# A second attention: folded queries rounded with the rotated ones, and ScalarE's context work placed after a tile's first cast

### What is the reference?

```python
q_c = _linear(q_c_lat, u_q_w, u_q_b).reshape(b, s, H, Dh)
q_r = _linear(q_c_lat, qr_w, qr_b).reshape(b, s, H, Dr)
q_r = _rope(q_r.transpose(0, 2, 1, 3)).transpose(0, 2, 1, 3)
...
q = jnp.concatenate([q_c, q_r], axis=-1)
k = jnp.concatenate([k_c, k_r], axis=-1)
scores = jnp.einsum('bqhd,bkhd->bhqk', q, k) * scale
probs = jax.nn.softmax(scores, axis=-1)
ctx = jnp.einsum('bhqk,bkhd->bqhd', probs, v).reshape(b, s, H * Dh)
return _linear(ctx, out_w, out_b)
```

### What was edited?

From the second head on, ScalarE writes the folded rows into the latent rows of `whole`, unrounded, beside the rotated rows that GpSimd adds up. One rounding by ScalarE and one subtraction by GpSimd then serve all 128 rows, and VectorE's `rest` is gone from the loop. The first head keeps its own subtraction. GpSimd no longer copies the bias to `beta_h`. ScalarE's `normalise` and `take_output` stand after `high(n, 0)`.

```diff
         def place_weights(head):
-            done = 9 * head
+            done = 8 * head
...
                 before = piece if head else piece - 5
                 if before > 0 or head:
-                    if rested_by(head, before):
-                        pe.wait_ge(rested, rested_by(head, before))
+                    if folded_by(head, before):
+                        if head:
+                            pe.wait_ge(folded, folded_by(head, before))
+                        else:
+                            pe.wait_ge(rested, folded_by(head, before))
                     pe.wait_ge(rotated, rotated_by(head, before))
...
                 if head and i == 0 and g == 0:
                     pe.wait_ge(rests_done, sums(head + 1, 0))
-                    pe.wait_ge(rested, 4 * (head + 1))
...
-            def rest(head, piece):
-                slot = q_slot(head, piece // 3)
-                dve.wait_ge(folded, 4 * head + piece // 3 + 1)
-                dve.scalar_tensor_tensor(out=q_lo[latent, slot, :], in0=piece_bank(head, piece)[latent, :], scalar=beta_h[latent, 0:1],
-                                         in1=q_hi[latent, slot, :].bitcast(F32), op0=ALU.add,
-                                         op1=ALU.subtract).then_inc(rested, 1)
+            def rest_first_fold(j):
+                dve.wait_ge(folded, j + 1)
+                dve.scalar_tensor_tensor(out=q_lo[latent, j, :], in0=piece_bank(0, 3 * j + 2)[latent, :],
+                                         scalar=beta[latent, 0:1], in1=q_hi[latent, j, :].bitcast(F32),
+                                         op0=ALU.add, op1=ALU.subtract).then_inc(rested, 1)
...
-                if n < TILES and piece_at(n) is not None:
-                    (rotate, rotate, rest)[piece_at(n) % 3](n // NT + 1, piece_at(n))
+                if n < TILES and piece_at(n) is not None and piece_at(n) % 3 < 2:
+                    rotate(n // NT + 1, piece_at(n))
                 invert(n - 2)
...
-            def fold(head, piece, halves_scored):
+            def fold(head, piece):
                 j = piece // 3
-                slot = q_slot(head, j)
                 act.wait_ge(piece_ready, 12 * head + piece + 1)
-                act.wait_ge(weights_in, 9 * (head + 1))
+                if (head, j) > (1, 0):
+                    act.wait_ge(rests_done, sums(head, j) - 1)
+                if head:
+                    act.activation(whole[latent, :], piece_bank(head, piece)[latent, :], ACT.Identity,
+                                   bias=beta[latent, head:head + 1]).then_inc(folded, 1)
+                else:
+                    act.activation(q_hi[latent, j, :], piece_bank(head, piece)[latent, :], ACT.Identity,
+                                   bias=beta[latent, 0:1]).then_inc(folded, 1)
+
+            def round_queries(head, j, halves_scored):
+                rows = slice(0, P) if head else rotary
+                act.wait_ge(added_up, sums(head, j) + 1)
+                if head:
+                    act.wait_ge(folded, 4 * head + j + 1)
                 if halves_scored:
                     act.wait_ge(score_ready, halves_scored)
-                act.activation(q_hi[latent, slot, :], piece_bank(head, piece)[latent, :], ACT.Identity,
-                               bias=beta_h[latent, 0:1]).then_inc(folded, 1)
-
-            def round_queries(head, j, halves_scored):
-                act.wait_ge(added_up, sums(head, j) + 1)
-                if halves_scored:
-                    act.wait_ge(score_ready, halves_scored)
-                act.copy(q_hi[rotary, q_slot(head, j), :], whole[rotary, :]).then_inc(round_done, 1)
+                act.copy(q_hi[rows, q_slot(head, j), :], whole[rows, :]).then_inc(round_done, 1)
...
                 exponential(n, 0)
+                high(n, 0)
                 normalise(n - 3)
                 take_output(n - LATER - 1)
-                high(n, 0)
                 exponential(n, 1)
...
             def take_weights(head):
                 pool.wait_ge(piece_ready, 12 * head)
-                pool.wait_ge(rested, 4 * head)
                 place_weights(head)
-                pool.tensor_copy(beta_h[latent, :], beta[latent, head:head + 1]).then_inc(weights_in, 1)
-                pool.wait_ge(weights_in, 9 * head + 9)
...
-                pool.tensor_tensor(q_lo[rotary, slot, :], whole[rotary, :], q_hi[rotary, slot, :].bitcast(F32),
+                rows = slice(0, P) if head else rotary
+                pool.tensor_tensor(q_lo[rows, slot, :], whole[rows, :], q_hi[rows, slot, :].bitcast(F32),
                                    ALU.subtract).then_inc(rests_done, 1)
```

More of the change, by code:

```diff
@@ L1047, in second_attention @@
         filled, weights_in = sem("b_filled"), sem("b_weights")
-        beta_h = sb(L, "beta_h", [P, 1])
         def place_weights(head):
-            done = 9 * head
+            done = 8 * head
             for r in range(2):
@@ L1081, in prepare @@
             cleared, bt_high, bt_rest, bt_mid = sem("l_cleared"), sem("l_bt_high"), sem("l_bt_rest"), sem("l_bt_mid")
-            qr_low, bt_low, offset = sem("l_qr_low"), sem("l_bt_low"), sem("l_offset")
+            qr_low, bt_low = sem("l_qr_low"), sem("l_bt_low")
             def tensor():
@@ L1227, in vector @@
                 dve.wait_ge(small_ready, 1)
-                dve.tensor_scalar(beta[latent, :], psP[0:C, D:D + NH], -SCALE, None, ALU.mult).then_inc(offset, 1)
+                dve.tensor_scalar(beta[latent, :], psP[0:C, D:D + NH], -SCALE, None, ALU.mult)
                 dve.tensor_tensor(bias_row[:, :], psP[:, 0:D], outb_s[:, :], ALU.add)
@@ L1306, in gpsimd @@
                 place_weights(0)
-                pool.wait_ge(offset, 1)
-                pool.tensor_copy(beta_h[latent, :], beta[latent, 0:1]).then_inc(weights_in, 1)
-                pool.wait_ge(weights_in, 9)
             vector()
@@ L1408, in rotated_by, with folded_by @@
             return 8 * head + 2 * (p // 3) + min(p % 3, 2)
-        def rested_by(head, p):
+        def folded_by(head, p):
             return 4 * head + p // 3
@@ L1462, in project @@
                 if before > 0 or head:
-                    if rested_by(head, before):
-                        pe.wait_ge(rested, rested_by(head, before))
+                    if folded_by(head, before):
[3 more added lines that the diff above has]
+                            pe.wait_ge(rested, folded_by(head, before))
                     pe.wait_ge(rotated, rotated_by(head, before))
                 bank = piece_bank(head, piece)
-                pe.wait_ge(weights_in, 9 * (head + 1))
+                pe.wait_ge(weights_in, 8 * (head + 1))
                 if kind < 2:
@@ L1740, in vector @@
                 first_keys(j)
-                rest(0, 3 * j + 2)
+                rest_first_fold(j)
             rest_first_keys(NB - 1)
@@ L1887, in scalar @@
             for piece in range(2, 12, 3):
-                fold(0, piece, 0)
+                fold(0, piece)
                 round_queries(0, piece // 3, 0)
@@ L1902, in scalar @@
                 if ahead and piece_at(n) is not None and piece_at(n) % 3 == 2:
-                    fold(n // NT + 1, piece_at(n), 2 * (n + 1))
+                    fold(n // NT + 1, piece_at(n))
                 high(n, 1)
@@ L2049, in load_small @@
             def load_small():
-                sp.wait_ge(rested, 4 * NH)
+                sp.wait_ge(folded, 4 * NH)
                 sp.dma_start(had[:, :, :], c_had.rearrange("s p n -> p s n")).then_inc(small_loaded, 16)
```

### Where does the old version spend its time?

One profiled execution on the slowest core, in us unless ns is written; L12 is line 12 of the kernel. 1 busy time (PEld: TensorE's weight loads), 2 busy tenths in 40 slices (PEclk: granted clock), 3 DMA queues, 4 the chain that ended last, 5 costly groups with the idle time before them and its releaser, 6 DMA issues.

```text
span 2464.7 us, 50680 instructions
## 1 busy us (share of the span) xinstructions
PE 2202.6 (89%) x18456; PEld 1585.4 (64%) x18544; DVE 2136.2 (87%) x3182; ACT 1825.7 (74%) x2608; POOL 1074.1 (44%) x1480
## 2 busy tenths in 40 slices
PE   4888888869997899999999999999999999988899
PEld 2444444446655677767767767767777767766687
DVE  6888888769987999999999999999999999987422
ACT  4877777735555788888888888888888888877411
POOL 3312112102224566656656657656656656622200
PEclk9999999979998999999999999999999999999899
DMA  3000000050000799999999999999999999999100
GB/s 129 1 2 2 2 1 2 1 116 1 1 1 1 136 184 193 196 189 187 198 190 193 194 192 192 192 192 189 195 192 194 188 192 192 200 193 192 32 18 18
DMA packets 1119318, 300.69 MB, mean 122 GB/s; under 512 B 1107232, under 2 KB 1116416, under 8 KB 1118208
## 3 DMA queue, kind: packets, MB, share of 16 engines
q1 hardware_dynamic: 1116224, 295.21, 69.3%
q10 hardware_dynamic: 2848, 2.23, 0.3%
HBM read 18.45 MB, written 2.10 MB: 8 GB/s over the span
## 4 chain that ended last, share of the span: by engine, by line
DVE 29%; PE 20%; issue 10%; ACT 4%; DMA 4%; SPq 0%; DVEq 0%; ACTq 0%
DVE lows L1648 13%; DVE parts L1664 13%; DMA partsT<-parts 4%; PE psS L1599 3%; PE psOb L1519 3%; PE psS L1502 2%; PE psS L1503 2%; PE psS L1504 2%; ACT parts L1848 2%; PE psOb L1555 1%; PE psOb L1520 1%; ACT prob L1838 1%; PE psOb L1619 1%; PE psPb L1619 1%; DVE shift L1656 1%
## 5 line engine op out<-in xcount | busy, mean ns | idle before, releaser
L1838 ACT ACTIVATE prob<-psS,shift 128x1024 f32<-128x1024 f32 x512 | 574.6, 1122 | 170.8 <-DVE shift L1656 161.4
L1664 DVE TENSOR_TENSOR parts<-prob,parts 128x1024 f16<-128x1024 f32 x512 | 660.0, 1289 | 22.6 <-ACT parts L1848 19.4
L1648 DVE TENSOR_REDUCE lows<-psS 128x1 f32<-128x1024 f32 x512 | 622.0, 1215 | 5.1 <-PE psS L1504 4.9
L1848 ACT CAST parts<-prob 128x1024 f16<-128x1024 f32 x512 | 536.7, 1048 | 24.4 <-DMA partsT<-parts 20.5
L1502 PE MATMUL psS<-k_hi,q_lo 128*128 128x512 f32 x1024 | 449.9, 439 | 101.1 <-ACT prob L1838 94.2
L1519 PEld LDWEIGHTS psOb<-kv,partsT 128*128 128x128 f16 x4096 | 357.0, 97 | 94.0 <-issue 75.5
L1519 PE MATMUL psOb<-kv,partsT 128*128 128x130 f16 x4096 | 397.0, 221 | 15.9 <-DMA partsT<-parts 15.9
L1503 PE MATMUL psS<-k_lo,q_hi 128*128 128x512 f32 x1024 | 407.3, 398 | 0.0
L1504 PE MATMUL psS<-k_hi,q_hi 128*128 128x512 f32 x1024 | 406.9, 397 | 0.0
L1520 PE MATMUL psOb<-kv,partsT 128*128 128x66 f16 x4096 | 386.9, 193 | 0.0
L1520 PEld LDWEIGHTS psOb<-kv,partsT 128*128 128x128 f16 x4096 | 360.4, 98 | 1.0 <-issue 1.0
(11 more groups left out here) (296 smaller groups left out, 3990.3 us busy)
## 6 DMA issues: line engine op xcount, KB each, us to landing
partsT<-parts SPq DMA_TRANSPOSE x512, 4.8
ef<-in_ewT SPq DMA_DIRECT2D x1, 2048.0 KB, 10.1
rf<-in_rwT SPq DMA_DIRECT2D x1, 2048.0 KB, 10.2
outw_s<-in_outwT SPq DMA_DIRECT2D x1, 2048.0 KB, 8.5
trig<-in_trig SPq DMA_DIRECT2D x2, 1024.0 KB, 10.9
out_x<-ot SPq DMA_DIRECT2D x16, 128.0 KB, 1.7
wug<-in_wupT SPq DMA_DIRECT2D x4, 256.0 KB, 3.5
wug<-in_wgateT SPq DMA_DIRECT2D x4, 256.0 KB, 3.4
```

What stands on the lines that cost most here:

```text
L1648: dve.tensor_reduce(lows[:, n % 2, g:g + 1], psS[:, (2 * n + g) % 3, :], AX_X, ALU.min).then_inc(half_min, 1)
L1664: dve.tensor_tensor(parts[:, s, 1, :], prob[:, g, :], parts[:, s, 0, :], ALU.subtract).then_inc(low_done, 1)
L1838: act.activation(prob[:, g, :], psS[:, (2 * n + g) % 3, :], ACT.Exp, bias=shift[:, n % 2:n % 2 + 1], scale=-1.0).then_inc(exp_done, 1)
L1848: act.copy(parts[:, s, 0, :], prob[:, g, :]).then_inc(high_done, 1)
```

### What were the times without the change?

| what | value |
| --- | --- |
| time, median of 3 runs | 2463.09 us (2462.38 to 2464.02) |
| the profiled execution's own time | 2466.08 us |
| its span in the profile | 2464.7 us |
| TensorE busy | 2202.6 us (89%) |
| VectorE busy | 2136.2 us (87%) |
| ScalarE busy | 1825.7 us (74%) |
| GpSimd busy | 1074.1 us (44%) |

### What was predicted before the run?

The prediction took VectorE to set the pace of the second attention's loop. It summed 61 (latent subtractions) + 12 (earlier first cast) - 9 (second cast) - 6 (GpSimd, TensorE) = 58 us, giving 2405 us, 8 times in 10 between 2388 and 2424 us.

### What happened to the run time?

The edit saved 0.93% of the run time.

The changed kernel takes 2439.58 us (median of 4 runs, 2436.75 to 2442.67) against 2462.74 us before, a ratio of 0.9907 with a 95% interval of 0.989 to 0.9924. It is 23 us faster; 58 us were forecast, and the time lies above the forecast range.

What follows compares the result with a forecast made beforehand.

Steps and rivals of the forecast that it cites:

- the direction: Whole kernel: faster by over 0.2% with chance 0.95, within 0.2% 0.03, slower 0.02.
- the gain at the spot: Second attention's loop, shift to low half: 1.02 us less per tile without VectorE's latent subtraction, 61 us over 60 tiles.
- until ScalarE or TensorE catches up: Second attention's loop: work leaving VectorE is worth nearly its length until one of these two engines sets the pace.
- the sum: Second attention's loop: the forecast gain, 61 + 12 - 9 - 6 = 58 us.
- the term for GpSimd and TensorE: Second attention's loop: 6 us off for low halves stretching beside GpSimd and TensorE's later release of the context bank.
- the 9 us taken off for the second cast: ScalarE's second cast in a tile: its slack is gone once VectorE is freed, costing 0.15 us per tile.
- The 12 us for the earlier first cast: ScalarE's first cast ahead of normalisation and taken output: 12 of the 17.5 us that low halves wait for it.
- The rival: Context sums read one cast later hold TensorE up, 0.35 us in each of 256 tiles: about 2495 us; slower 0.02.

### Why was the prediction wrong?

Three words first. A low half is VectorE's subtraction that writes the low part of a tile's probabilities for 1024 keys; a folded tile is one of the four in a head in which a folded piece of the next head's queries is made; an output tile is one in which ScalarE takes an output and GpSimd adds it.

**What held: the direction, and the gain at the spot.** The prediction said that VectorE sets the pace of the loop, and that a folded tile loses 1.02 us between shift and low half when VectorE's latent subtraction goes. In a folded tile that takes no output the distance fell from 1.24 us to 0.24 us. The subtraction's removal alone, with ScalarE's order as before, measured 2438.7 us against 2463 us; it is the whole of the 23 us.

**The step that failed: the gain was to hold "until ScalarE or TensorE catches up".** What caught up was neither. It was the row of DMAs that transposes the probabilities, and the sum had no term for it. This is the main cause. With the transposed bytes halved, the kernel before fell only from 2463 to 2446.5 us, and the changed kernel from 2439.6 to 2401.4 us: the change is then worth 45.1 us instead of 23.2 us, so 22 of the 35 us that were missing lay there. In the kernel before, the first 14 heads took the same time with half the transposes (1271.6 us against 1272.1 us), so there the DMAs followed VectorE, and what that cut gave came later in the program. In the changed kernel the same heads went from 1248.0 to 1228.5 us.

The way of it is in the waits. A half's probabilities are written to one of four slots, the ring, and ScalarE's cast waits until the transposes of the half four back have landed. Over the first 14 heads the casts waited 1.0 us for a slot before and 32.0 us after. In the 13 heads after the first, VectorE got 19 us back when the transposes were halved: low halves no longer waited for casts (10.5 us to nothing), the reciprocal waited 4.5 us less, and the low halves lasted 4.2 us less in all. SyncE's queue, which issues the transposes, tells the same: from the end of one issue to the end of the low half that the next one needs, it stood free for 4 to 8 us in each of these heads before; after, for 0.1 us at most in the heads with 6 output tiles, and for 2 to 5 us in those with 10. The profile before had a hint: in the stretch from 900 to 2100 us the DMA share already stood at 1.14. It was passed over because no engine waited long for the DMAs.

**How much the transposes could give.** With GpSimd's additions cut short and the transposes whole, the 13 heads after the first took 88.7 us each, and SyncE's queue never stood free for a low half in them. With 32 transposes of probabilities in a head that is 2.77 us for one, the shorter transposes of the contexts counted in. The kernel before took 90.9 us a head. So while the transposes stay, the loop had an estimated 2.2 us a head to give, some 33 us over 15 heads; by this estimate 58 us were out of reach. The DMAs moved 197 GB/s in that run. The Trainium skill, page "DMA: Bandwidth & Descriptors", section "Latency and other measured facts", gives 261 GB/s for transposing DMAs with a non-contiguous middle dimension. By it a transpose of 128 x 2048 f16 values (524 KB) would take an estimated 2.0 us. No run here kept that pace, and the measured 2.77 us decides.

**The other 13 us: the term for GpSimd and TensorE was too small.** The prediction took off 6 us for longer low halves and for TensorE's later release together. With the transposes halved, the heads with 6 output tiles gained 5.2 us (91.2 to 86.0), more than was forecast for a head (58 us over 15 heads, 3.9 us), so the 9 us taken off for the second cast were not lost there. Those with 10 gained 0.7 us (90.4 to 89.7). In their folded tiles VectorE's reciprocal comes before TensorE's output matmul has ended (22.5 us of waiting in all, 1.2 us before), GpSimd's additions of 1.28 us run at that time, and the low half, which waits while one of them runs, took 2.19 us in such a tile instead of 1.23 us. With the transposes halved and GpSimd's two additions cut short as well, the two kinds of heads take the same 85.8 us and the kernel 2371.0 us. With whole transposes the short additions gave only 8.7 us, with halved ones 30.4 us; the halved transposes gave 38.2 us alone and 59.9 us with the short additions. So there are two limits, each of which hides part of the other's relief.

**The 12 us for the earlier first cast did not come.** The normalisation and the taken output behind the first cast, alone on the kernel before, made it 5.5 us slower (ratio 1.0023, 1.0013 to 1.0032). The low halves' wait for casts fell from 16.1 to 10.1 us, as argued, but GpSimd got its output one cast later, its additions of outputs stretched from 735 to 1313 ns beside the low halves, and these grew from 1290 to 1320 ns. In the changed kernel, with whole transposes, the new order makes no difference (2438.7 us with the old one). The low halves' wait for casts stands at 19.5 us there, because the casts wait for ring slots; with the transposes halved it is 0.7 us.

**The rival was not it.** The fear was that the context sums, read one cast later, would hold TensorE up in every tile and make the kernel slower. It was faster; reading them early again changed nothing; and with the sums still read late TensorE did more in the same stretch once the transposes were halved.

**What stays open.** A deeper ring was not tried, and no run tells whether the row of transposes is held by the transfers or by their issuing on SyncE's queue: halving the bytes eased both. Nor does any run tell whether the 13 us are all GpSimd's turns, or in part TensorE's late output matmuls: the reciprocal waited 17.5 us for them with the transposes halved, and still 19.7 us when GpSimd's additions were short as well and both kinds of heads ran at 85.8 us. Moving the reciprocal behind the low half, with whole transposes, gave nothing (2439.3 us); with halved ones it was not tried.

### What carries over to other kernels?

When work is taken off the engine that sets the pace, the next limit may be a queue that nobody waits for yet: look at the pace at which the DMAs follow each other beside the engines' busy shares, here 2.77 us of transposing for each half against the 2.84 us that a half took (90.9 us over 32). A second limit can be seen only when the first is lifted, so an experiment that relieves one suspect and gives little does not clear it: look at which wait grew instead. Before a tuned order of instructions is changed for one engine's wait, check whom the moved instructions hand their results to.

### What did the runs show of the hardware?

With whole transposes the DMA share stood at 1.13 to 1.16, with 191 to 197 GB/s, in all eight kernels (900 to 2100 us), and at 0.59 to 0.60 with 100 to 107 GB/s when their bytes were halved. So the share alone does not tell a full row: it was 1.14 where SyncE's queue stood free for some us in each head, and 1.16 where it never did. From issue to landing a transpose took 4.2 us at the least, and the halved one 3.0 us.

In the rows shown, VectorE's subtraction of two operands in SBUF and GpSimd's additions do not slow each other a little; one stands until the other is done (1.23 us alone, 2.19 us when GpSimd had begun 0.18 us before). VectorE's minimum over scores in PSUM took 1215 ns before and 1216 ns after, with GpSimd busier by 88 us, and shows no such effect.
